# Cross-attention on one core: TensorE's slot regrouped into two halves, bias rows padded to 128 partitions

### Which function is being tuned?

```python
Q = relu(queries @ Wq + bq); K = relu(keys @ Wk + bk); V = relu(values @ Wv + bv)
# split into 16 heads of d = 16
key_masks = sign(abs(sum(K, axis=-1)))
scores = einsum('hbqd,hbkd->hbqk', Q_, K_) / d ** 0.5
scores = where(key_masks == 0, NEG, scores)
scores = where(tril == 0, NEG, scores)          # causal
attn = softmax(scores)
out = einsum('hbqk,hbkd->hbqd', attn, V_)
out = queries + relu(out @ Wo + bo)
return (out - mean) / (std + EPS)               # over features, ddof=1
```

### What was edited?

TensorE's slot has two halves instead of four steps. Each half does the transposed scores of two chunks, the scores of two chunks, whole projections, and the values' product of two chunks: the query or key projection (all six products at once) in the first half, the output and then the values' projection in the second. The values' products run with a lag of one half, so those of chunks 2 and 3 come in the next slot's first half. `bias_parts` grows from 3 to 128 partitions, zero below the three rows, and its products use all 128 rows of ones. The other engines' orders follow. On ScalarE, what stood after the first exponential stands after the second, and the projection's evacuation after the fourth. On VectorE, the blocks of the slot became functions, called in a new order; the residual comes last in the slot, the first part of the keys moves from r = 3 to the next r = 0, the key masks from r = 0 to r = 1, and the scales from r = 0 to r = 1. The splitting of x, the normalisation and the queue's filling of the query stack move by one slot.

```diff
-        bias_parts = sb("bias_parts", [3, 2 * H], BF16)
+        bias_parts = sb("bias_parts", [P, 2 * H], BF16)
...
+        shift_t = misc_bank[:].bitcast(BF16)[0:2 * NH, 0:P]
+        key_sum = misc_bank[:, P:P + G]
...
-                if r == 1 and s.has((n - 5) // G, NG):
-                    fill_stack(s, (n - 5) // G, 0)
...
+                if r == 0 and s.has((n - 4) // G, NG):
+                    fill_stack(s, (n - 4) // G, 0)
...
-            def project_qk(s, step):
+            def project_qk(s):
...
-                for j in range(3 * step, 3 * step + 3):
+                for j in range(6):
...
-                pe.matmul(dst, ones_bf[0:3, :], bias_parts[:, 0:H], start=True, stop=False)
+                pe.matmul(dst, ones_bf[:], bias_parts[:, 0:H], start=True, stop=False)
...
+            def transpose_shift(s):
+                b = s.n - LB - 1
+                wait(pe, parts_done, s.seqs(b + 1))
+                pe.transpose(shift_t, shift_parts[:, b % 2, :, :].rearrange("p m h -> p (m h)"),
+                             id_bf[:]).then_inc(shiftT_ready, 1)
+
+            def key_sums(s, g):
+                wait(pe, part1_done, s.at(2 * g + 2, 4))
+                for b in range(G):
+                    for t in range(KT):
+                        mm = pe.matmul(key_sum[:, b:b + 1], parts[1][0][:, t, tok(b)], ones_bf[:, 0:1],
+                                       start=(t == 0), stop=(t == KT - 1))
+                mm.then_inc(ksum_ready, 1)
+
+            def project_out(s):
+                b = s.n - LW
+                if b % G == 0:
+                    wait(pe, o_lo_done, s.groups(b // G + 1))
+                if s.has(s.n - LB - 1, NB):
+                    wait(pe, shift_done, s.seqs(s.n - LB))
+                if s.n % G == 1 and s.has((s.n - 5) // G, NG):
+                    wait(pe, key_bias_done, s.at(2 * ((s.n - 5) // G + 1), 4))
+                dst = misc_bank[:, 0:H]
+                pe.matmul(dst, ones_bf[:], bias_parts[:, H:2 * H], start=True, stop=False)
+                for j in range(6):
+                    k, (a, m) = j // 3, splits[j % 3]
+                    mm = pe.matmul(dst, (o_hi, o_lo)[a][:, k, tok(b)], (w_hi, w_lo)[m][3][:, k, :],
+                                   start=False, stop=(j == 5))
+                mm.then_inc(wo_ready, 1)
...
             def slot(s):
                 n, r = s.n, s.n % G
-                for c in range(NC):
+                for pair in range(2):
+                    chunks = (2 * pair, 2 * pair + 1)
                     if s.has(n - LC, NB):
-                        scores_t(s, c)
+                        for c in chunks:
+                            scores_t(s, c)
                     if s.has(n - LB, NB):
-                        scores(s, c)
-                    if c < 2 and s.has(n, NB):
-                        project_qk(s, c)
...
+                        for c in chunks:
+                            scores(s, c)
+                    if pair == 0:
+                        if s.has(n - 1 - LW, NB):
+                            wait(pe, z_done, s.seqs(n - LW))
+                        if r == 1 and s.has((n - 5) // G, NG):
+                            key_sums(s, (n - 5) // G)
+                        if s.has(n - LB - 1, NB):
+                            transpose_shift(s)
+                        if s.has(n, NB):
+                            project_qk(s)
+                        if s.has(n - LC - 1, NB):
+                            for c in (2, 3):
+                                weighted_v(s, n - LC - 1, c)
+                    else:
+                        if s.has(n - LW, NB):
+                            project_out(s)
+                        if s.has(n - LV, NB):
+                            project_v(s)
+                        if s.has(n - LC, NB):
+                            for c in (0, 1):
+                                weighted_v(s, n - LC, c)
...
```

```diff
+                scored, shifted = s.has(n - LB, NB), s.has(n - LB - 1, NB)
+                if r == 0 and s.has((n - 20) // G, NG):
+                    variance(s, (n - 20) // G)
+                if scored:
+                    row_max(s, 0)
+                if shifted:
+                    shift_rows(s)
+                if r == 0 and s.has((n - 4) // G, NG):
+                    first_part(s, (n - 4) // G, 1)
+                if r == 2 and s.has(n // G, NG):
+                    first_part(s, n // G, 0)
+                if scored:
+                    row_max(s, 1)
+                if r == 0 and s.has((n - 16) // G, NG):
+                    out_rest(s, (n - 16) // G)
+                if r == 1 and s.has((n - 5) // G, NG):
+                    key_masks(s, (n - 5) // G)
+                if r == 3 and s.has(n // G, NG):
+                    second_part(s, n // G, 0)
+                if scored:
+                    row_max(s, 2)
+                if r == 1 and s.has((n - 21) // G, NG):
+                    scales(s, (n - 21) // G)
+                if scored:
+                    row_max(s, 3)
+                    shift_of(s)
+                if r == 0 and s.has((n - 4) // G, NG):
+                    second_part(s, (n - 4) // G, 1)
+                if r == 1 and s.has((n - 13) // G, NG):
+                    reciprocals(s, (n - 13) // G)
+                if s.has(n - LW, NB):
+                    residual(s)
```

More of the change, by code:

```diff
@@ L320, in _ @@
             sp.wait_ge(bias_step, 4)
-            sp.dma_start(bias_parts[:], bias_parts1.rearrange("a m f -> a (m f)")).then_inc(bias_parts_in, 16)
+            sp.wait_ge(pool_const, 1)
+            sp.dma_start(bias_parts[0:3, :], bias_parts1.rearrange("a m f -> a (m f)")).then_inc(bias_parts_in, 16)
             sp.wait_ge(masks_done, 1)
@@ L330, in _ @@
                         sp.dma_start(dst, src).then_inc(const_in, 16)
-            sp.wait_ge(pool_const, 1)
             for j in range(2):
@@ L428, in project_qk @@
                 src = (xT_hi, xT_lo) if tensor == 0 else (cT_hi[g % 2], cT_lo[g % 2])
[L429 to L434, removed]
-                for j in range(3 * step, 3 * step + 3):
+                if r == 0:
+                    wait(pe, x_lo_done, s.groups(g + 1))
+                if r == 2:
+                    wait(pe, c_lo_done, s.groups(g + 1))
+                wait(pe, qk_evac, s.seqs(n))
+                for j in range(6):
                     k, (a, b) = j // 3, splits[j % 3]
@@ L438, in project_qk @@
                                    src[a][:, k, :], start=(j == 0), stop=(j == 5))
-                if step == 1:
-                    mm.then_inc(qk_ready, 1)
+                mm.then_inc(qk_ready, 1)
             def project_v(s):
@@ L588, in _ @@
                     dst = misc_bank[:, 0:H]
-                    pe.matmul(dst, ones_bf[0:3, :], bias_parts[:, H:2 * H], start=True, stop=False)
+                    pe.matmul(dst, ones_bf[:], bias_parts[:, H:2 * H], start=True, stop=False)
                     pe.matmul(dst, fix_mean_t[:, 0, :], fix_wo[:, 0, :], start=False, stop=False)
@@ L628, in slot @@
                     g = (n - 16) // G
-                    if c == 0 and r == 0 and s.has(g, NG):
+                    if c == 1 and r == 0 and s.has(g, NG):
                         wait(act, mult_done, s.at(2 * (g + 1), 4))
@@ L633, in slot @@
                     b = n - LC - 1
-                    if c == 0 and s.has(b, NB):
+                    if c == 1 and s.has(b, NB):
                         g = b // G
@@ L641, in slot @@
                                        ACT.Copy).then_inc(o_evac, 1)
-                    if c == 0 and r == 1 and s.has(n // G, NG):
+                    if c == 1 and r == 1 and s.has(n // G, NG):
                         split_c(n // G, s)
@@ L650, in slot @@
                                        ACT.Relu).then_inc(v_evac, 1)
-                    if c == 2 and s.has(n, NB):
+                    if c == 3 and s.has(n, NB):
                         g, t, tensor = n // G, r % 2, r // 2
@@ L659, in slot @@
                     g = n // G + 1
-                    if c == 3 and r == 1 and s.has(g, NG):
+                    if c == 3 and r == 2 and s.has(g, NG):
                         split_x(g, s)
-                    g = (n - 21) // G
-                    if c % 2 == 1 and r in (1, 2) and s.has(g, NG):
-                        j = 2 * (r - 1) + c // 2
+                    g = (n - 22) // G
+                    if c % 2 == 1 and r in (2, 3) and s.has(g, NG):
+                        j = 2 * (r - 2) + c // 2
                         wait(act, scale_done, s.groups(g + 1))
@@ L700, in second_part, with row_max @@
                 dve.tensor_copy(parts[tensor][1][:], rest[:]).then_inc(part2_done, 1)
+            def row_max(s, c):
+                b = s.n - LB
+                wait(dve, s_ready, s.chunks(NC * b + c + 1))
+                if c == 0:
+                    wait(dve, parts_done, s.seqs(b - 1))
+                dve.tensor_reduce(neg_max[:, b % 2, CH * c:CH * c + CH],
```

(128 more changed lines are left out.)

### What does the profiler show before the change?

One profiled execution on the slowest core, in us unless ns is written; L12 is line 12 of the kernel. 1 busy time (PEld: TensorE's weight loads), 2 busy tenths in 40 slices (PEclk: granted clock), 3 DMA queues, 4 the chain that ended last, 5 costly groups with the idle time before them and its releaser, 6 DMA issues.

```text
span 1126.2 us, 34349 instructions
## 1 busy us (share of the span) xinstructions
PE 1041.7 (92%) x12162; PEld 734.5 (65%) x12162; DVE 782.0 (69%) x1708; ACT 668.6 (59%) x1061; POOL 595.0 (53%) x431
## 2 busy tenths in 40 slices
PE   2499999999999999999999999999999999999862
PEld 1366677767767676667677767676777677666542
DVE  3166677777777777777877777777777777787632
ACT  2246666666666666666666666666666666665531
POOL 4554556555565565555656555565565655554111
PEclk9789999999999999999999999999999999999865
DMA  7766666768777676787777777776767777766342
GB/s 129 182 175 192 186 181 189 199 185 225 199 191 200 190 198 179 205 219 192 200 193 191 194 191 208 205 198 199 197 185 197 199 208 213 196 172 179 85 92 79
DMA packets 149598, 208.29 MB, mean 185 GB/s; under 512 B 33774, under 2 KB 67629, under 8 KB 149550
## 3 DMA queue, kind: packets, MB, share of 16 engines
q1 hardware_dynamic: 149550, 207.64, 68.9%
HBM read 68.19 MB, written 17.83 MB: 76 GB/s over the span
## 4 chain that ended last, share of the span: by engine, by line
PE 75%; DVE 6%; issue 4%; SPq 2%; DMA 1%; ACT 1%; POOL 0%; DVEq 0%; POOLq 0%; ACTq 0%
PE qk_bank L437 13%; PE st_bank L487 12%; PE pv_bank L501 12%; PE misc_bank L544 10%; PE v_bank L452 8%; PE s_bank L473 8%; PE s_bank L476 2%; PE st_bank L490 2%; PE misc_bank L541 2%; PE v_bank L449 2%; DVE o_lo L779 2%; PE misc_bank L532 1%; DVE neg_max L725 1%; SPq L385 1%; DMA recip_all<-recip_dram 1%
## 5 line engine op out<-in xcount | busy, mean ns | idle before, releaser
L626 ACT ACTIVATE probs<-st_bank,key_bias 128x512 f32<-128x512 f32 x512 | 351.9, 687 | 297.2 <-PE st_bank L490 294.6
L725 DVE TENSOR_REDUCE neg_max<-s_bank 128x4 f32<-128x512 f32 x512 | 350.8, 688 | 161.4 <-PE s_bank L476 160.2
L869 POOL TENSOR_TENSOR rest<-proj,part 128x512 f32<-128x512 f32 x128 | 172.6, 1369 | 158.3 <-DVE part L696 156.7
L501 PE MATMUL pv_bank<-probs,v_aug 128*32 128x128 f32 x4096 | 221.2, 286 | 8.4 <-ACT o_raw L640 7.3
L487 PE MATMUL st_bank<-stack_q,stack_k 128*128 128x128 bf16 x2048 | 204.3, 222 | 3.2 <-DMA stack_q<-shift 3.2
L473 PE MATMUL s_bank<-stack_k,stack_q 126*128 126x128 bf16 x2048 | 200.0, 220 | 2.6 <-DMA stack_k<-part 1.9
L904 POOL TENSOR_TENSOR o_all<-o_all,recip_all 128x512 f32<-128x512 f32 x64 | 80.5, 1279 | 229.1 <-DMA recip_all<-recip_dram 229.1
L875 POOL TENSOR_TENSOR part<-rest,part 128x512 bf16<-128x512 f32 x128 | 155.7, 1238 | 83.8 <-DVE part L700 83.8
L487 PEld LDWEIGHTS st_bank<-stack_q,stack_k 128*128 128x128 bf16 x2048 | 116.3, 98 | 105.4 <-issue 100.2
L473 PEld LDWEIGHTS s_bank<-stack_k,stack_q 126*128 126x128 bf16 x2048 | 142.5, 98 | 4.6 <-issue 4.0
L501 PEld LDWEIGHTS pv_bank<-probs,v_aug 128*32 128x32 f32 x4096 | 82.7, 108 | 85.0 <-issue 35.3
(11 more groups left out here) (88 smaller groups left out, 1868.2 us busy)
## 6 DMA issues: line engine op xcount, KB each, us to landing
stack_q<-part SPq DMA_DIRECT2D x192, 256.0 KB, 4.1
stack_k<-part SPq DMA_DIRECT2D x192, 256.0 KB, 4.1
xT_raw<-xT SPq DMA_DIRECT2D x32, 512.0 KB, 4.2
cT_raw<-cT SPq DMA_DIRECT2D x32, 512.0 KB, 3.8
x_rows<-x SPq DMA_DIRECT2D x32, 512.0 KB, 3.5
o_all<-o_raw SPq DMA_DIRECT2D x128, 128.0 KB, 4.1
recip_all<-recip_dram SPq DMA_DIRECT2D x128, 128.0 KB, 2.9
out<-z SPq DMA_DIRECT2D x32, 512.0 KB, 3.2
```

The source lines that it names most:

```text
L501: mm = pe.matmul(pv_bank[2 * D * j:2 * D * (j + 1), c * P:(c + 1) * P], v_aug[:, b % RING, CH * c + j, :], probs[:, c, j * P:(j + 1) * P], ...
L626: act.activation(probs[:, c, :], st_bank[c % 2][:], ACT.Exp, bias=key_bias[:, b % RING:b % RING + 1], scale=D ** -0.5).then_inc(exp_done, 1)
L725: dve.tensor_reduce(neg_max[:, b % 2, CH * c:CH * c + CH], s_bank[c % 2][:].rearrange("p (h k) -> p h k", k=P), AX.X, ALU.max, negate=True ...
L869: pool.tensor_tensor(rest[:, t, :], proj[tensor][:, t, :], parts[tensor][0][:, t, :], ALU.subtract).then_inc(rest_done, 1)
```

### What were the times without the change?

| | |
|---|---|
| time, median of 3 | 1129.86 us (1127.48 to 1136.9) |
| the profiled execution's own time | 1127.88 us |
| its span | 1126.2 us |
| mean granted TensorE clock | 0.966 of full speed |
| TensorE busy with matmuls | 1041.7 us (92%) |
| VectorE busy | 782.0 us (69%) |
| ScalarE busy | 668.6 us (59%) |
| GpSimd busy | 595.0 us (53%) |
| DMA queue 1, share of 16 engines | 68.9% |
| from one sequence to the next, mid-run | 7.93 us (the same piece of the chain starts at 499.77 and at 507.70) |

### What was predicted before the run?

TensorE was taken to bound the kernel in mid-run. Savings of 0.20 + 0.05 + 0.43 - 0.10 = 0.58 us over about 126 sequences give 73 us; 1130 - 73 + 10 of new waits = 1067 us, range 1038 to 1105.

### Faster or slower?

Run time stayed within half a per cent, up by 0.47%.

The changed kernel takes 1134.28 us (median of 20 runs, 1126.17 to 1143.51), the kernel before 1128.79 us over as many runs. The ratio is 1.0047, 95% interval 1.0024 to 1.0070: half a per cent slower, where 5.6% less time was forecast. The ratio leaves out one slow run of the changed kernel (1143.51 us).

A forecast was written before the change was run, and what follows sets the result against it.

The forecast's parts named there:

- TensorE bounds the kernel before, and its pieces would get shorter: In mid-run TensorE holds 75% of the chain that ended last; shorter TensorE pieces save 0.58 us per sequence of 7.93 us.
- The transposed scores: On TensorE, two chunks in a row avoid the extra 0.10 us behind the values' product twice per sequence: 0.20 us saved.
- The bias products with their projections: On TensorE, padding the three-row bias products at output and values' projections wins up to 0.54 us per sequence, 0.43 counted.
- the values' bias behind the output projection: On TensorE, the values' bias product now directly follows the output projection and gives 0.10 us per sequence back.
- The joined query or key projection: On TensorE, joining two halves of 0.74 us saves one entry, perhaps 0.05 us per sequence.
- Padding carries most of it: Padding the bias rows at output and values' projections supplies 0.43 us of the 0.58 us saved per sequence.
- Some 10 us of new waits: Cost expected from VectorE's new order, with a crowded fourth slot and the residual last: some 10 us over the run.
- the crowded slot: Every fourth VectorE slot holds first part, output rest, variance and second part besides its maxima: about 8.1 us in 7.4.
- The strongest way to the other side: VectorE's crowded slot holds TensorE back 5 us in each of 32 groups, 160 us: 1217 us; slower by over 1%, 0.06.

### Why was the prediction wrong?

The main cause of the measured outcome is the new order of VectorE's slot. The residual, which reads the bank that TensorE needs next, stands last, behind the second part (a cast that needs GpSimd's `rest`) and the reciprocals. With the residual moved ahead of these two and nothing else touched, the changed kernel took 1059.24 us instead of 1134.28. A second, smaller cause is that GpSimd's long instructions hold VectorE's operations up: with one of them cut into four, in the changed kernel's own order, it took 1110.27 us.

- **TensorE bounds the kernel before, and its pieces would get shorter.** Right, and the gain per sequence undersized: I forecast 0.58 us per sequence, and undisturbed slots show 7.93 - 7.09 = 0.84. The transposed scores gave 0.22 us (0.20 forecast). The bias products with their projections gave (0.21 + 0.92) + (0.21 + 0.91) - (0.11 + 0.72) - (0.13 + 0.71) = 0.58 us, where I had counted 0.43 and taken 0.10 back for the values' bias behind the output projection; that product takes 0.13 us, so there was nothing to take back. The joined values' products gave some 0.16 us (2 x 0.57 against 3 x 0.36 + 0.22), which I had not counted. The joined query or key projection lost 0.11 us (1.59 against 2 x 0.74), where I had expected to win 0.05.
- **Padding carries most of it.** Right: with the padding alone the old kernel took 1066.78 us against 1131.43, 7.31 us per sequence. That this equals my number for the whole change is chance.
- **"Some 10 us of new waits."** This is the step that failed. I saw the crowded slot (first part, output rest, variance and second part, 8.1 us in a slot of 7.4) and that the residual stands last, and summed VectorE's durations only. But VectorE works through its slot in program order, so an operation that waits for another engine, or is held up by it, makes everything behind it late. The second part waited 23.7 us for GpSimd in 508 us of the loop, and the crowd of the next slot (the scales' last operation at up to 2.06 us behind GpSimd's subtraction, reciprocals 0.74) stood ahead of the residual too. TensorE's regrouping had also cut the time that the residual has, from 3.95 to 2.69 us between the output projection and the next use of its bank. TensorE waited 66.3 us for the residual over the span, instead of 2.6.
- **The clock.** Left out of the forecast. After some of these waits TensorE ran at the lower level; with the residual moved, the mean granted clock in mid-run was 1.00 instead of 0.96 and 0.98, and the same matmuls took 946.9 us instead of 967.0. So the clock cost an estimated 20 us; no run changed it by itself. The residual's waits are 51 us shorter there (31.1 + 29.8 - 9.9), and with these 20 us that makes 71 of the 73.1 us by which the two spans differ.
- **The strongest way to the other side**, the crowded slot that holds TensorE back, came nearest; I priced it at 160 us and gave all slower outcomes 6%. It is half of what happened: 31.1 us of the residual's wait come from that slot, 29.8 us from the next one, and much of it was VectorE waiting or held up, not work. An estimated 126 x 0.84 = 106 us were there to win, and the loss (80.4 us more idle time and those 20 us of clock) was of the same size. A trace in which VectorE was busy 69% of the time told me nothing of which operation would stand behind which.

Why the second part waits has two candidates, neither of them run by itself: the first part now stands in the same slot, and GpSimd does another operation (`std`) ahead of the `rest` that the second part needs. Whether the regrouped slot without padding would be slower or faster than the old kernel was not run either. With both residual and scales moved, the changed kernel took 1053.46 us against 1066.78 for padding alone, so regrouping is worth something once VectorE's order fits it.

### What carries over to other kernels?

When one engine gets faster, look at the operation that frees its next buffer, and at what stands ahead of it in the other engine's program order: an operation there that waits for a third engine delays the release by its whole wait, however idle that engine is on average. Put what releases the bottleneck's buffer first, and what only feeds later stages behind it. When a change has a cheap local part and a reordering, measure the local part alone: here it gave 5.9%, and the rest took it back.

### What did the hardware show that was not expected?

- A product of three contraction rows between products of 128 rows costs more than its columns. Three rows: 0.21 us for itself and 0.92 for the six products behind it; 128 rows: 0.11 and 0.72, for the same columns. Behind three rows the weight load of the first of the six starts 0.21 us after the bias product does (503.51 against 503.30 us) and together with its own product; with 128 rows it starts together with the bias product (514.55 us, both). The Trainium skill, "TensorE: Matmul & The Clock Gate", section "LDWEIGHTS (loading the stationary operand)", says that a load's time goes by its columns and not by the contraction rows. The loads themselves agree (91 ns for three rows and 99 ns for 128). With the padding alone the old kernel took 1066.78 us instead of 1131.43, so the row count is the cause; that the cost lies in the change from one row count to the other fits the starts of the loads, but is not shown.
- A VectorE operation on four elements per partition took up to 2.06 us when GpSimd had started a long instruction just ahead, and the standstill passed to another operation (`shift_parts`, 239 to 699 ns on average) when that one was moved.
- Waits of 0.60 and 1.00 us, with 0.46 us of work between them, were followed by 3.85 us at a granted clock of 0.56: 1.52 us lost behind 1.60 us of waiting. A single wait of 1.69 us (up to 491.71 us) was followed by 0.59 from 492 to 495 us, while one of 1.42 us was not followed by a lower clock.
